# Feed-forward products ahead of their routers, and GpSimd's LayerNorm chains over two groups of heads in the third attention

## The edit

`router` and `experts` become one block, `ffn_block`. It makes gate and up products of the first 3, 4 and 3 chunks (`ahead`) in the routers' time, at places that `fill_pe` and `fill_act` set. ScalarE copies the up product of these out of PSUM beside taking silu, and GpSimd multiplies the two. VectorE multiplies by the route later (`weigh`). TensorE then stays `ahead` chunks ahead of the down products. The router's PSUM tiles lie in the banks of `y`; some of its SBUF tiles lie in buffers of other stages; the weights have `ahead + 2` slots instead of 3. The loops are unrolled. In the third attention GpSimd's chain takes two groups of four heads at a time, at steps 1, 3 and 5; VectorE's normalisation lags the projection by 3 steps instead of 2, and TensorE's transposes and ScalarE's scaling of them by 4 instead of 3; the buffers of these have 6 slots instead of 4.

```diff
-def experts(pg, name, n_chunks, slots, body, weights, scratch, tiles, segments, pool_prog=None):
...
-def router(pg, name, E, rows, w_key, scratch, allocate, pool_prog, act_prog, vector_prog, pe_prog=None, sp_prog=None, slots=None):
+def ffn_block(pg, name, E, rows, scratch, weights, n_chunks, ahead, tiles, segments, pool_last, allocate, pool_prog, act_prog, vector_prog, pe_prog,
+              sp_prog=None):
...
+    SW, SH = ahead + 2, ahead + 1
...
+        def bank(i):
+            return y[:, 2 * i:2 * i + 2, :].rearrange("p a d -> p (a d)")
+        r.lg = bank(0).rearrange("p (b e) -> p b e", e=64)
+        r.tp = r.ot = [bank(1), bank(2)]
+        r.rows = [bank(3), bank(0)]
+        allocate(r, sb)
...
+        early = 2 * ahead
...
             sp.wait_ge(r.kept, 2)
-            sp.dma_start(scratch, r.cwT[:]).then_inc(r.stored, 16)
+            sp.dma_start(scratch, r.cwT).then_inc(r.stored, 16)
             sp.wait_ge(r.stored, 16)
+            if moving:
+                turn_in(0)
+                turn_in(1)
+            else:
+                for j, (at, n) in enumerate(tiles):
+                    sp.dma_start(route[:, j, :], spread(at, n)).then_inc(route_in[j], 16)
+            for c in range(SW, n_chunks):
+                if moving and (c - SW + 1) % 3 == 0:
+                    turn_in((c - SW + 1) // 3 + 1)
+                sp.wait_ge(downs, c - SW + 1)
+                sp.dma_start(w[:, c % SW, :], weights[c]).then_inc(w_in[c % SW], 16)
 
         @block.gpsimd
         def _(pool):
             pool_prog(r, pool)
+            for n in range(early):
+                pool.wait_ge(copied, n + 1)
+                pool.wait_ge(silu_done, n + 1)
+                nc.gpsimd.tensor_tensor(h[:, n // 2, cols(n)], sil[:, n % 2, :], upc[:, n % 2, :], ALU.mult).then_inc(early_done, 1)
+            if pool_last:
+                pool_last(pg, pool)
 
         @block.tensor
         def _(pe):
+            def up(n):
+                c, half = divmod(n, 2)
+                pe.wait_ge(w_in[c % SW], 16 * (c // SW) + 16)
+                if n >= 2 and n - 2 < early:
+                    pe.wait_ge(copied, n - 1)
+                    pe.wait_ge(silu_done, n - 1)
+                elif n >= 2:
+                    pe.wait_ge(mul_done, n - 2 - early + 1)
+                for m in range(2):
+                    for k in range(KD):
+                        last = nc.tensor.matmul(gu[half][:, m, :], w[:, c % SW, (2 * k + m) * P:(2 * k + m + 1) * P],
+                                                pg.xnT[:, k, cols(n)], start=(k == 0), stop=(k == KD - 1))
+                last.then_inc(gu_done, 1)
+
...
+            def down(c):
+                pe.wait_ge(routed, 2 * c + 2)
+                for t in range(B):
+                    last = nc.tensor.matmul(y[:, t, :], h[:, c % SH, t * P:(t + 1) * P], w[:, c % SW, WG:CHUNK],
+                                            start=(c == 0 and t % 2 == 0), stop=False, skip_group_check=True)
+                    if c == n_chunks - 1 and t % 2:
+                        last.then_inc(y_done, 1)
+                if c < n_chunks - 1:
+                    last.then_inc(downs, 1)
+
...
+            r.fill_pe = fill
             pe.wait_ge(r.w_in, 16)
...
+            pe_prog(r, pe)
...
+            fill(early - filled[0])
+            pe.wait_ge(r.kept, 2)
+            for c in range(n_chunks):
+                if c + ahead < n_chunks:
+                    up(2 * (c + ahead))
+                    up(2 * (c + ahead) + 1)
+                down(c)
 
         @block.scalar
         def _(act):
+            s = nc.scalar
+            filled = [0]
+
+            def silu(n):
+                act.wait_ge(gu_done, n + 1)
+                if 2 <= n < early + 2:
+                    act.wait_ge(early_done, n - 1)
+                if n < early:
+                    s.activation(upc[:, n % 2, :], gu[n % 2][:, 1, :], ACT.Copy).then_inc(copied, 1)
+                s.activation(sil[:, n % 2, :], gu[n % 2][:, 0, :], ACT.Silu).then_inc(silu_done, 1)
+
...
             act_prog(r, act)
             for g in range(2):
                 act.wait_ge(r.turned, g + 1)
-                nc.scalar.activation(r.cwT[:, g * HALF:(g + 1) * HALF], r.tp[g][0:rows, :], ACT.Copy).then_inc(r.kept, 1)
+                s.activation(r.cwT[:, g * HALF:(g + 1) * HALF], r.tp[g][0:rows, :], ACT.Copy).then_inc(r.kept, 1)
+            for n in range(filled[0], 2 * n_chunks):
+                silu(n)
 
         @block.vector
         def _(dve):
+            v = nc.vector
             vector_prog(r, dve, Chain(dve, r.steps))
+
+            def multiply(n):
+                c = n // 2
+                dve.wait_ge(silu_done, n + 1)
+                if n % 2 == 0 and c >= SH:
+                    dve.wait_ge(downs, c - SH + 1)
+                v.tensor_tensor(h[:, c % SH, cols(n)], sil[:, n % 2, :], gu[n % 2][:, 1, :], ALU.mult).then_inc(mul_done, 1)
+
+            def weigh(c):
+                buf, use = route_of(c)
+                dve.wait_ge(route_in[buf], 16 * use + 16)
+                for n in (2 * c, 2 * c + 1):
+                    if n < early:
+                        dve.wait_ge(early_done, n + 1)
+                    else:
+                        dve.wait_ge(mul_done, n - early + 1)
+                    v.tensor_tensor(h[:, c % SH, cols(n)], h[:, c % SH, cols(n)], route[:, buf, cols(n)], ALU.mult).then_inc(routed, 1)
+
+            for c in range(n_chunks):
+                weigh(c)
+                if c + ahead < n_chunks:
+                    multiply(2 * (c + ahead))
...
+        r.fill_act(2)
+
+    def pe_prog(r, pe):
+        r.fill_pe(2)
...
+        r.one = pg.ctxt[:].rearrange("p b (k e) -> p b k e", e=E)
+        r.oneT = pg.xn[:, 0:B // 2, :].rearrange("p b d -> p (b d)")
...
+        r.prod = pg.xn[:, B // 2:B, :].rearrange("p (a b) (n e) -> p a (b n) e", a=2, e=E)
...
     def pe_prog(r, pe):
+        r.fill_pe(2)
         pe.wait_ge(r.vec_done, 2)
...
+        r.fill_pe(4)
 
     def act_prog(r, act):
         exp_scalar(r, act)
+        r.fill_act(2)
         for g in range(2):
             act.wait_ge(r.pe_done, g + 1)
-            nc.scalar.activation(r.oneT[:, g * HALF:(g + 1) * HALF], r.ot[g][:], ACT.Copy).then_inc(r.act_done, 1)
+            nc.scalar.activation(r.oneT[:, g * HALF:(g + 1) * HALF], r.ot[g], ACT.Copy).then_inc(r.act_done, 1)
+        r.fill_act(4)
...
+        r.fill_act(3)
+
+    def pe_prog(r, pe):
+        r.fill_pe(3)
...
-            raw = sb("raw", [P, 4, U, DH])
-            half = sb("half", [P, 5, U])
-            mv = sb("mv", [P, 4, U, 2])
-            bn = sb("bn", [P, 4, U, 6])
-            rs = sb("rs", [P, 4, 3, U])
+            raw = sb("raw", [P, 6, U, DH])
+            half = sb("half", [P, 5, 2, U])
+            mv = sb("mv", [P, 6, U, 2])
+            bn = sb("bn", [P, 6, U, 6])
+            rs = sb("rs", [P, 3, 6, U])
...
-            wide = sb("wide", [P, U, P])
-            of = sb("of", [P, 2, U, P])
+            spare = pg.ctxt[:].rearrange("p b d -> p (b d)")
+            wide = spare[:, 1024:1536].rearrange("p (u n) -> p u n", u=U)
+            of = spare[:, 0:1024].rearrange("p (a u n) -> p a u n", a=2, u=U)
...
-                        if job := norm_due(t, 0, pi, ai):
-
-                            _, _, l, buf = job
+                        if pi is not None and t in (1, 3, 5):
+                            two = slice(t - 1, t + 1)
                             g, ch = nc.gpsimd, Chain(pool, s["aggr"])
...
+                            n = item(pi) * 3 + t // 2
+                            ch.base = n * AGGR
+                            even, odd = bn[:, two, :, 0:3], bn[:, two, :, 3:6]
+                            diff, var, mean = rs[:, 2, two, :], rs[:, 0, two, :], mv[:, two, :, 0]
+                            pool.wait_ge(s["stats"], 2 * n + 2)
+                            ch.add(g.tensor_tensor(diff, even[:, :, :, 1], odd[:, :, :, 1], ALU.subtract))
+                            ch.add(g.tensor_tensor(var, even[:, :, :, 2], odd[:, :, :, 2], ALU.add))
+                            ch.link(g.tensor_tensor(mean, even[:, :, :, 1], odd[:, :, :, 1], ALU.add))
...
-                            g.tensor_tensor(rs[:, buf, 1, :], var, half[:, 0], ALU.pow).then_inc(s["rstd"], 1)
+                            g.tensor_tensor(rs[:, 1, two, :], var, half[:, 0], ALU.pow).then_inc(s["rstd"], 1)
...
-                        if job := norm_due(t, 2, pi, ai):
-                            _, _, l, buf = job
-                            dve.wait_ge(s["rstd"], l + 1)
+                        if job := norm_due(t, 3, pi, ai):
+                            _, u, l = job
+                            dve.wait_ge(s["rstd"], l // 2 + 1)
                             for j in range(U):
-                                last = nc.vector.tensor_scalar(raw[:, buf, j, :], raw[:, buf, j, :], mv[:, buf, j, 0:1],
```

(105 more changed lines are left out.)

55 lines of the change are left out of this document (24 added, 31 removed).

## The program it belongs to

```python
router_logits = x @ gate_weight.T
router_probs = softmax(router_logits)
router_top_value, router_indices = top_k(router_probs, 8)
routing_weights = router_top_value / clip(sum(router_top_value), 1e-12)
...
combine = sum(one_hot(rerouted_indices, 32) * routing_weights[..., None], axis=1)

def expert_step(y, params):
    wgu, wd, cw = params
    g, u = split(x @ wgu.T, 2)
    h = silu(g) * u
    return y + h @ wd.T * cw[:, None]
```

## Baseline

| | us |
|---|---|
| median of three runs | 2070.52 (2068.43 to 2072.03) |
| the profiled execution, its own time | 2077.71 |
| its span | 2075.9 |
| TensorE busy | 1637.5 (79%) |
| VectorE busy | 1184.1 (57%) |
| ScalarE busy | 813.9 (39%) |
| GpSimd busy | 721.5 (35%) |
| mean granted TensorE clock | 0.84 |
| matmuls of the routers' logits start at | 313.9, 656.4, 1502.0 |
| matmuls of the experts' gate and up start | 330.9 to 500.4, 704.1 to 945.7, 1523.3 to 1681.9 |
| third attention, GpSimd's power instructions start | 1017.3 to 1464.5 |

### Its profile

How to read it: one execution, slowest core, us unless ns; L and a number is a source line. 1 busy time by engine, 2 the same in 40 slices (tenths; PEclk the granted TensorE clock), 3 DMA queues, 4 the chain that set the end, 5 groups by cost and what they waited for, 6 DMA issues and landing times. The chain is left out here.

```text
span 2075.9 us, 26147 instructions
## 1 busy us (share of the span) xinstructions
PE 1637.5 (79%) x8443; PEld 1015.1 (49%) x8484; DVE 1184.1 (57%) x2685; ACT 813.9 (39%) x1839; POOL 721.5 (35%) x1442
## 2 busy tenths in 40 slices
PE   7688878998785599994488888888679989636762
PEld 5322234555554355553156566566545565425551
DVE  5799972223554533325778888888832255562235
ACT  3888862111322111113377777777621112312220
POOL 0022210000100479301578888888300000036662
PEclk9755558999786799997799999999989988757786
DMA  1288761110403022111100000000011100335535
GB/s 69 54 164 158 159 140 37 38 38 16 162 1 125 23 103 72 52 55 42 41 1 1 1 1 1 1 1 1 24 26 38 38 30 1 121 132 197 196 119 218
DMA packets 174489, 139.99 MB, mean 67 GB/s; under 512 B 142065, under 2 KB 154993, under 8 KB 170658
## 3 DMA queue, kind: packets, MB, share of 16 engines
q1 hardware_dynamic: 164898, 113.31, 19.4%
q0 software_dynamic: 7104, 23.60, 3.5%
q10 hardware_dynamic: 2368, 1.61, 0.2%
HBM read 85.43 MB, written 19.50 MB: 51 GB/s over the span
## 5 line engine op out<-in xcount | busy, mean ns | idle before, releaser
L304 PE MATMUL l1e_gu<-x_normT,l1e_w 128*128 128x512 f32 x384 | 169.6, 595 | 0.2 <-DVE l1e_h L350 0.2
L1881 ACT ACTIVATE l0m_pf<-l0m_s,l0m_bias,l0x_sq 128x1024 int16<-128x1024 f32 x128 | 154.0, 1203 | 38.8 <-POOL l0m_bias L1813 38.8
L1423 PE MATMUL l2x_pr<-l_w,l2x_xq 128*128 128x512 bf16 x538 | 135.4, 388 | 42.6 <-ACT credits L42 40.7
L1907 DVE TENSOR_REDUCE l0m_mx<-l0m_s 128x1 f32<-128x1024 f32 x128 | 156.0, 1220 | 21.5 <-PE l0m_s L1823 20.1
L1823 PE MATMUL l0m_s<-l0x_kT,l0x_qT 48*128 48x512 bf16 x256 | 124.9, 615 | 36.9 <-ACT l0m_pf L1881 32.9
L1552 DVE TENSOR_SCALAR l2x_raw<-l2x_raw,l2x_mv,l2x_rs 128x128 f32<-128x128 f32 x384 | 128.3, 394 | 20.5 <-POOL l2x_rs L1402 20.0
L348 DVE TENSOR_TENSOR l1e_h<-l1e_sil,l1e_gu 128x512 f32<-128x512 f32 x48 | 33.0, 688 | 164.6 <-ACT l1e_sil L333 156.5
L1813 POOL TENSOR_SCALAR l0m_bias<-l0m_mx,l0x_nsq 128x1 f32<-128x1 f32 x128 | 46.4, 362 | 227.5 <-DVE l0m_mx L1907 226.1
L304 PE MATMUL l0e_gu<-x_normT,l0e_w 128*128 128x512 f32 x272 | 120.7, 597 | 0.0
L304 PEld LDWEIGHTS l1e_gu<-x_normT,l1e_w 128*128 128x128 f32 x384 | 73.3, 191 | 83.4 <-issue 81.1
L304 PE MATMUL l2e_gu<-x_normT,l2e_w 128*128 128x512 f32 x256 | 113.1, 595 | 0.0
(11 more groups left out here) (527 smaller groups left out, 3773.3 us busy)
## 6 DMA issues: line engine op xcount, KB each, us to landing
l3m_w<-in_l_moe SPq DMA_DIRECT2D x16, 1280.0 KB
l1e_w<-in_l_ffn SPq DMA_DIRECT2D x24, 384.0 KB, 3.0
l_rows<-zero_row SPq DMA_DIRECT2D x8, 1024.0 KB, 11.1
l_w<-l_rows SPq DMA_DIRECT2D x8, 1024.0 KB, 12.5
l0e_w<-in_l_ffn SPq DMA_DIRECT2D x17, 384.0 KB
l2e_w<-in_l_ffn SPq DMA_DIRECT2D x16, 384.0 KB, 3.1
l1e_route<-l_route SPq DMA_DIRECT2D x8, 512.0 KB
l2q_wps<-in_l_wp SPq DMA_DIRECT2D x16, 256.0 KB, 2.7
```

The costliest lines, as they stand in the source:

```text
L304: last = nc.tensor.matmul(gu[half][:, m, :], w[:, slot, (2 * k + m) * P:(2 * k + m + 1) * P], pg.xnT[:, k, half * HALF:(half + 1) * HALF], ...
L1423: last = nc.tensor.matmul(flat(pr[t % 2][:]), src[:, k, tokens], pg.l2_w3[:, part, k, at:at + W], start=(k == 0 and part == 0), stop=(k == ...
L1881: nc.scalar.activation(pf[:, n % 4, :], s_ps[n % 3][:], ACT.Exp, scale=sq[:, b, h:h + 1], bias=bias[:, n % 4:n % 4 + 1], accum_out=sm[:, b ...
L1907: nc.vector.tensor_reduce(mx[:, n % 4:n % 4 + 1], s_ps[n % 3][:], AX, ALU.max).then_inc(s["maxed"], 1)
```

## Expected

The prediction took TensorE to set the end where the change acts. Gains of 20.5 us (first and third gaps), 25 us (second gap) and 18 us (third attention) sum to 63 us: 2007 us, range 1985 to 2030.

## Timing with the edit

Faster: a run takes 3.7% less time than it did.

The kernel after the change takes 1991.94 us (median of 4 runs, 1990.2 to 1993.65) beside 2070.1 us before: a ratio of 0.9627, 95% interval 0.961 to 0.9644, or 78 us less.

The account below looks back on a forecast made before the run.

Parts of the forecast that it names:

- TensorE sets the end in the feed-forwards: Where the change acts, TensorE never rests once expert products run: 175.00 us for the first block's 17 chunks, 10.3 us each.
- The first and third gaps: TensorE's 9.3 and 13.2 us idle around the first and third routers are covered, less about 1 us each: 20.5 us.
- The second gap: Around the second router, 31.8 us of TensorE idle exceed 27.4 us of early products; less some 2 us, 25 us gained.
- GpSimd's multiplications of early products simply fit beside the matmuls: In the routers' time, GpSimd's multiplies for early products fit beside 3.4 us of matmuls for each half.
- The cold clock is paid earlier, not twice: TensorE's low granted clock around the routers, 0.50 to 0.54, is paid earlier but not a second time.
- The third attention: Half as many GpSimd chains of twice the width there shorten TensorE's waiting; 18 us gained over the whole attention call.
- half of TensorE's 38.8 us of waiting for the probabilities: In 400 us of the third attention, TensorE waits 38.8 us for GpSimd's normalised probabilities; half is won back.
- VectorE's load as a mere limit: In the third attention, VectorE's 342.53 us busy of 400 us allows no great gain.
- The strongest way to the other side: Third attention: doubled chains last twice as long, block probabilities; later normalisation stretches 16 passes by 5 us: 80 against 45, 2105 us.

## Review

### Why the prediction was right, and where its sizes were off

The forecast was 2007 us (1985 to 2030) and the measured time 1991.94 us, inside the range and on the fast side: 78 us less instead of 63. The main cause is TensorE's idle time around the three routers, which early expert products now fill. With the new single block but these products moved behind the route weights the kernel took 2033.8 us, 42 us more than the changed one, 36 us of it in the three feed-forwards themselves; with all the feed-forward changes and the old third attention it took 2018.9 us, 52 us less than before.

**TensorE sets the end in the feed-forwards.** Right: once the route weights are there it is busy for 168.50 of 168.50 us in the first and 225.90 of 225.90 us in the second. From the first logits matmul to the last down product the three fell by 10.5, 25.6 and 14.2 us.

**The first and third gaps, forecast at 20.5 us.** Mis-sized: they brought 24.7 us. The forecast took their idle time, 9.3 and 13.2 us, less 1 us each for waits. The trace after shows no such wait (TensorE busy for 10.20 of 10.20 us and 15.00 of 15.00 us), and the forecast left out the bf16 matmuls that zeroed the sums, some 1.2 us in each feed-forward (from 329.7 to 330.9 us in the first), which have gone. 9.3 + 13.2 + 2.4 = 24.9 us. That this meets the 24.7 us so closely is in part luck, as it leaves out the clock, told below: in these two the first products cost some 3 us more than before the change, and the transposes of the route weights, which now run at full clock, 1.7 us less.

**The second gap, forecast at 25 us.** Right in size, 25.6 us, with another limit. Of 31.8 us of idle time 8.38 us are left while TensorE waits for VectorE's route weights, and 0.56 us for ScalarE, so 22.9 us are filled. The zeroing that went is 1.3 us, and the clock gives 0.9 us on balance (next paragraph): 25.1 us. The forecast had the limit in the 27.4 us of early products; the trace has it in where they stand. Six of their eight halves came early, and the last two, which had their weights in SBUF, stand behind the route weights in TensorE's program. Moving them forward could bring up to their 6.9 us and was not tried. The forecast also had GpSimd's multiplications of early products simply fit beside the matmuls. In the first and third routers TensorE did not wait for them, but in the second they hold VectorE up twice on its way to the route weights, by about 1.0 us each (1.19 instead of 0.22 us, 3.33 instead of 2.29 us), and TensorE waits there.

**The cold clock is paid earlier, not twice.** Missed in the second router, by little. There 16 early products take 8.87 us, where the 16 that came first before the change took 7.82 and 16 at full clock take 6.9: 2.0 us over instead of 0.9. After the pause of 8.38 us it is paid again: the granted clock is 0.50 in the transposes and 0.91 in the 7.3 us behind them, and 32 products take 14.52 us where 32 at a granted clock of 1.00 took 13.90. So 1.7 us more than before go to the low clock. On the other side the one-hot transposes and the similarity products now follow a busy TensorE and take 1.09 and 2.02 us instead of 1.97 and 3.75, 2.6 us less. In the first and third routers there is no second pause; the start costs more there, too, 16 products 9.35 us and 24 products 13.28 us, where full clock gives 6.9 and 10.3.

**The third attention, forecast at 18 us.** Right in direction and a little small: 22.5 us in the traces. The step that failed is the term of half of TensorE's 38.8 us of waiting for the probabilities (the forecast puts 18 us for the whole stage without a reason given, where half of that wait there, 40.6 us, is 20.3). Nearly all of that wait went, 40.6 to 0.4 us, as GpSimd's busy time in the stage fell from 377.2 to 246.8 us, but TensorE's wait for the normalised groups rose from 9.2 to 38.6 us in 400 us. The forecast used VectorE's load as a mere limit. VectorE is now what TensorE waits for: before the change VectorE was busy for 401.8 of 481.1 us, after it for 410.2 of 458.5 us. GpSimd's multiplications of the probabilities fall on more of its quantising instructions now: three groups of these took 87.3 us before and 116.7 us after. With the multiplications cut to 4 columns of 512 the three took 81.9 us, VectorE was busy for 37.9 us less and the stage took 18.5 us less.

**The strongest way to the other side** was that chains of twice the length block the probabilities behind them, and that the later normalisation stretches each pass, 80 us in all. There was a danger of that size, but by another path. With the wide chains and the old lags the third attention took 597.8 us, 60 us more than before. TensorE waited only 0.4 us for the probabilities there; VectorE waited 76.9 us for the reciprocal deviations, as a chain over two groups starts only when the second has its statistics, and TensorE 108.6 us for the normalised groups behind it. The later normalisation, which the forecast counted among the risks, is what avoids this. Nor do the chains last twice as long: their additions take 0.20 us at either width, and the power 1.64 us instead of 1.03. With the power replaced by a multiplication, at the old lags, the stage fell by 59 us. The new lags with chains over one group brought 3.5 us at most.

**What the sum lacks.** 50.3 + 22.5 = 73 us of the 78 are found in the stages that changed. The rest lies in stages that the change does not touch. There the traces differ by 14.6 us, more than the 5 us that are left of the medians' 78, as the profiled execution of before was 7.6 us above its median and that of after 1.7 us below. They show the last two, 385.3 and 372.2 us, apart by 13 us, of which some 3 us are the clearing of semaphores that moved out of them; the fourth attention took 97.8 or 97.9 us in five of the six kernels of the experiments and 100.5 in the sixth, where the changed kernel has 94.7. Why was not looked for.

### What to carry to other kernels

Work that does not depend on a short serial stage's result belongs in that stage's time on the engine that sets the end; its gain is that engine's idle time there, wait by wait, plus whatever filler instructions disappear. Two small instruction chains made into one of twice the width save fixed cost but start later, so the consumer's lag has to move with them: the same pairing cost 60 us at the old lag (537.6 to 597.8 us) and brought 19 us at the new one (534.1 to 515.1 us). When a helper engine is relieved, look at which of the others its remaining wide instructions now run beside.

### What the runs showed of the hardware

GpSimd and VectorE hold each other up, and small instructions suffer most for their size. In the second router VectorE's instructions stand beside GpSimd's multiplications of early products (128x512 in float32, about 1.27 us each; two of them start at 675.48 and 678.91). VectorE after the change:

```profile
675.37 0.22 DVE L608 TENSOR_TENSOR l1r_first<-l1r_cand,l1r_bj 128x32 f32<-128x32 f32 x1
675.62 1.19 DVE L609 TENSOR_TENSOR l1r_bj<-l1r_bj,l1r_cand 128x32 f32<-128x32 f32 x1
...
677.10 0.22 DVE L609 TENSOR_TENSOR l1r_bj<-l1r_bj,l1r_cand 128x32 f32<-128x32 f32 x1
...
678.99 3.33 DVE L619 TENSOR_TENSOR ctx_tok<-ctx_tok,l1r_w 128x2048 f32<-128x2048 f32 x1
```

An instruction of 32 elements takes 1.19 us, where the same instruction takes 0.22 us undisturbed, and the last, of 2048 elements, 3.33 us. This was the last one before the change, with GpSimd idle:

```profile
691.10 2.29 DVE L630 TENSOR_TENSOR l1r_one<-l1r_one,l1r_w 128x2048 f32<-128x2048 f32 x1
```

In the third attention the int16 step of the quantisation takes 0.29 us alone and 1.01 us when it starts just behind such a multiplication; its mean was 989 ns with chains in pairs and old lags, 518 ns in the changed kernel, and 294 ns there once the multiplications were narrow. GpSimd loses too: beside VectorE's last two quantising instructions one of these multiplications takes 1.38 us (at 1179.94), where the shortest takes 1.03, and one power of a pair 2.09 us (at 1193.71), where the shortest takes 1.64. The Trainium skill, "SBUF — State Buffer", section "SBUF: two separate sides", has the two engines share one pair of ports under an exclusive lock that is held for a whole instruction, against VectorE's two-port modes and its instructions with two SBUF inputs. The trace agrees: these three instructions of VectorE, begun while GpSimd's had 1.13, 1.18 and 0.87 us to go, lost 0.97, 1.04 and 0.72 us, about the rest of GpSimd's instruction whatever their own length.

On GpSimd a small addition or multiplication takes no longer at twice the width: most of the chain's have a median of 0.20 us for 4 elements per partition and for 8. The power does: its medians are 1.03 us for 4 elements and 1.64 us for 8. An estimate from these two points is 0.15 us for each element and 0.4 us fixed.
